# Moving the query projection of a fused attention layer two units ahead

## The chip, the cores and the metric

The kernel runs on the 8 cores of one Trainium2 chip. Every core runs the same program on its own data, and none talks to another. The metric is the device time in microseconds (us) of the slowest core; it is given as the median of several runs. The engines are named as the profile names them: PE is TensorE, whose weight loads stand apart as PEld, DVE is VectorE, ACT is ScalarE, POOL is GpSimd, and SP issues the loads.

## What is computed

The input is x of shape (4, 256, 512). The layer is: x = x + 0.5 ffn(norm(x)); x = x + attention(norm(x)); x = x + 0.5 ffn(norm(x)). The ffn is one 512 by 512 matrix with a low-rank addition, whose columns are normalised. The attention has 32 query heads and 8 key/value heads of width 128:

```
q = h @ Wq; k = h @ Wk; v = h @ Wv; g = k          # 4 query heads share one k, v
o_lin = gla_scan(softmax(q), softmax(k), v, log_sigmoid(g) / 16)   # gated linear attention
y = sliding_window_attn(rope(q), rope(k), v)       # windows of 64, this one and the one before
o = bfloat16(0.5 * y + 0.5 * o_lin) @ Wo
```

So each query head is used twice: rotated (for the window) and as a softmax over its 128 columns (for the linear part).

## The kernel before

Each core takes 128 rows of x (its OWN tile) and needs the 128 rows in front of them (its PAST tile) for keys and values. After a first part with the norms and the first ffn, a loop runs over 8 units. A unit is one key/value head with its 4 query heads. Behind the loop come the last output projections and the second ffn.

There is no scheduler: each engine has its instructions in an order that is written out by hand, and engines wait for each other by semaphores. One unit u goes like this.

- PE: `project_kv(u + 1)` (L313, in two parts), the turns of the rotated k (L365) and of the rotated q (L373), the scores (L390), the turns of the softmaxed q and k (L397, L403), a filler, the linear scores (L420), the turn of the gated k (L425), a filler, the raw k of the next unit (L336), the state (L432), a filler, the turns of the mixed scores (L441), and the two products that make the output of the heads (L449, L453). The fillers are the two halves of `project_q(u + 1)` (L309, `k` 0 and 1, then 2 and 3) and the heads of `output(u - 3)` (L345 and L347), since `LAG = 3`.
- DVE: copy the rotated k (L803), mask the scores (L836), make qg and kg (L845 to L857), `prepare_k(u + 1)` (L761), mask the linear scores (L869), mix both (L879), `max_q(u + 1)`, the cosine part of `rotate_q(u + 1)`, copy the turned mix (`copy_m`, L809), the sine part of `rotate_q`, `invert_k`, `sum_gates` (L797), `invert_q`.
- ACT: `open_gates(u)`, the copies of the last heads and of the turned q (L601, L618), `split_wo` (L498), `copy_kv(u + 1)` (L536), the exponentials of the scores (L633), `exp_k`, the copy of the gated k (L644), `bend_gates(u + 1)`, the state copies (L652, L653), `soften(u + 1)`, `exp_q(u + 1)` (L546).
- POOL: `widen_o(u - 1)`, `split_wo` (L943), `rope_k(u + 1)`, `rope_q(u + 1)` (L921), `scale_k`, `scale_q`.

All q projections go through one PSUM bank, `q_bank`. A new projection may begin only when the one before was rotated by DVE and exponentiated by ACT:

```
pe.wait_ge(q_rotated, u)
pe.wait_ge(q_exp, u)
pe.wait_ge(wq_in[u % QBUF], 16 * (u // QBUF + 1))
```

The tiles that q leaves behind (`rc_q`, `rs_q`, `es_q`, `nmax_q`, `esum_q`, `erec_q`) have two buffers each. Wq has two buffers too (`QBUF = 2`); SP loads the third share as soon as the first projection has read its own (L216), after `wkv` and ahead of `wo`, all in one queue. In unit 7 nothing is left to project; its fillers are the outputs of units 4, 5 and half of 6.

## Time and profile before

| what | us |
|---|---|
| median of 3 runs | 160.0 (159.71 to 160.37) |
| the profiled execution | 159.17 |
| its span on the slowest core (core 6) | 157.4 |
| spans of the 8 cores | 156.1 to 157.4 |
| PE busy in the span | 148.8 (95%) |
| DVE, ACT, POOL busy | 99.1, 99.3, 80.6 |

The span runs from the first to the last instruction of a core; the execution's own time is 1.8 us longer than the longest span. A PE row "x8" in the loop means eight instructions, since a float32 matmul is issued as two. The start of a matmul row lies up to 0.2 us ahead of the time at which the chain of waits counts it, since matmuls overlap.

### The profile page before, as it was taken

Reading aid. Unit: us, or ns where it says so; the run is one execution under the profiler, and the core shown is the slowest. Engines: PE = TensorE matmul, PEld = TensorE weight load, DVE = VectorE, ACT = ScalarE, POOL = GpSimd, SP = SyncE. Lnnn points to the kernel's source line nnn. Section 1 sums busy time; section 2 is a strip of 40 time slices with the busy share of each in tenths; the row PEclk is TensorE's granted clock in tenths of the full one; section 3 lists DMA queues with packets and bytes.
Section 4 is the critical chain, followed back from the end, with each engine's and each line's share of the span. In section 5 each row is a group of like instructions: output and inputs, shape, how many; then the busy total and the mean of one; then the engine's idle time right before and its main releaser. Section 6 shows DMA issues by size and latency. Waiting matters only on the chain.

```text
span 157.4 us, 2582 instructions; the slowest of 8 cores (156.1 to 157.4 us)
## 1 busy us (share of the span) xinstructions
PE 148.8 (95%) x718; PEld 109.3 (69%) x718; DVE 99.1 (63%) x321; ACT 99.3 (63%) x344; POOL 80.6 (51%) x82
## 2 busy tenths in 40 slices
PE   7999889599999999999999999999999999999992
PEld 7743437379558666965876887689678868687781
DVE  2567774431995597299549837962987699167541
ACT  3174221576869778976876887688678677972130
POOL 3013200353349943954895296559448952975100
PEclk9999999959999999999999999999999999999999
DMA  5999990299443758295475718363400610000001
GB/s 145 217 350 311 349 327 21 62 287 307 147 133 133 244 160 264 62 297 155 158 217 190 235 48 296 112 246 98 173 0 0 210 60 0 0 0 2 4 0 67
DMA packets 5102, 23.96 MB, mean 152 GB/s; under 512 B 576, under 2 KB 960, under 8 KB 3040
## 3 DMA queue, kind: packets, MB, share of 16 engines
q1 hardware_dynamic: 4752, 23.33, 46.6%
q10 hardware_dynamic: 336, 0.46, 1.1%
q8 instruction: 6, 0.10, 0.2%
q14 instruction: 8, 0.07, 0.2%
HBM read 23.53 MB, written 0.26 MB: 151 GB/s over the span
## 4 chain that ended last, share of the span: by engine, by line
PE 87%; DVE 5%; ACT 4%; issue 2%; POOL 1%; DVEq 0%; ACTq 0%; POOLq 0%
PE bank L324 19%; PE bank L309 15%; PE bank L420 5%; PE bank L259 5%; PE bank L390 5%; PE bank L345 4%; PE bank L453 4%; PE bank L449 4%; PE bank L347 4%; PE bank L273 4%; PE bank L372 2%; PE bank L475 2%; PE bank L284 2%; PE bank L397 2%; PE bank L441 1%
## 5 line engine op out<-in xcount | busy, mean ns | idle before, releaser
L943 POOL TENSOR_TENSOR wo_lo<-wo_raw,wo_hi 128x512 fp32r<-128x512 f32 x32 | 43.2, 1359 | 4.8 <-ACT wo_hi L498 4.6
L324 PE MATMUL bank<-wkv_raw,xT 128*128 128x256 f32 x128 | 31.7, 394 | 1.4 <-DVE rs_k L775 1.4
L309 PE MATMUL bank<-wq_raw,xT 128*128 128x512 f32 x64 | 30.2, 594 | 0.0
L324 PEld LDWEIGHTS bank<-wkv_raw,xT 128*128 128x128 f32 x128 | 24.5, 197 | 5.2 <-DVE rs_k L775 1.6
L921 POOL TENSOR_TENSOR rc_q<-rc_q,rs_q 128x512 f32<-128x512 f32 x8 | 10.2, 1270 | 30.0 <-DVE rs_q L757 30.0
L836 DVE CUSTOM_DVE_ANT_0 sc<-bank,cst 128x128 f32<-128x128 f32 x32 | 7.5, 288 | 21.2 <-PE bank L390 21.2
L498 ACT ACTIVATE wo_hi<-wo_raw 128x512 fp32r<-128x512 f32 x32 | 19.8, 625 | 0.0
L633 ACT ACTIVATE sc<-sc,scmin 128x128 f32<-128x128 f32 x32 | 12.5, 390 | 7.0 <-DVE scmin L836 7.0
L309 PEld LDWEIGHTS bank<-wq_raw,xT 128*128 128x128 f32 x64 | 10.9, 190 | 8.3 <-issue 7.6
L345 PE MATMUL bank<-wo_hi,o_r 128*128 128x512 f32 x32 | 15.5, 486 | 0.0
L926 POOL TENSOR_TENSOR rc_k<-rc_k,rs_k 128x256 f32<-128x256 f32 x8 | 5.8, 731 | 16.8 <-DVE rs_k L775 16.8
L546 ACT ACTIVATE es_q<-bank,nmax_q 128x128 f32<-128x128 f32 x32 | 11.3, 367 | 4.5 <-DVE rs_q L757 4.5
L347 PE MATMUL bank<-wo_lo,o_r 128*128 128x512 f32 x32 | 12.6, 394 | 0.0
L420 PEld LDWEIGHTS bank<-kg,qg 128*128 128x128 f32 x64 | 8.1, 191 | 2.8 <-DVE kg L857 2.5
L879 DVE SCALAR_TENSOR_TENSOR mix<-sc,srec,bank 128x128 f32<-128x128 f32 x32 | 9.0, 342 | 1.6 <-DVE bank L869 1.5
L449 PE MATMUL bank<-qg,state 128*128 128x256 f32 x32 | 8.5, 388 | 1.0 <-ACT state L653 1.0
L536 ACT ACTIVATE kv<-bank 128x512 f32<-128x512 f32 x8 | 4.8, 598 | 6.9 <-PE bank L324 6.8
L390 PEld LDWEIGHTS bank<-krT,qrT 128*128 128x128 f32 x64 | 8.3, 191 | 0.9 <-ACT qrT L618 0.5
L420 PE MATMUL bank<-kg,qg 128*128 128x64 f32 (+1 forms) x64 | 8.8, 280 | 0.1
L931 POOL TENSOR_TENSOR es_q<-es_q,erec_q 128x512 f32<-128x512 f32 x8 | 8.7, 1092 | 0.0
L390 PE MATMUL bank<-krT,qrT 128*128 128x128 f32 x64 | 8.4, 275 | 0.0
L566 ACT ACTIVATE lnk<-bank 128x256 f32<-128x256 f32 x8 | 3.1, 387 | 8.0 <-PE bank L336 8.0
(121 smaller groups left out, 315.1 us busy)
## 6 DMA issues: line engine op xcount, KB each, us to landing
wq_raw<-wq_dram SPq DMA_DIRECT2D x8, 1024.0 KB, 5.5
wo_raw<-wo_dram SPq DMA_DIRECT2D x8, 1024.0 KB, 6.0
wkv_raw<-wkv_dram SPq DMA_DIRECT2D x8, 512.0 KB, 6.2
effT<-fwT_dram SPq DMA_DIRECT2D x4, 256.0 KB, 7.6
cst<-consts_dram SPq DMA_DIRECT2D x1, 512.0 KB, 12.5
x<-xs_dram SPq DMA_DIRECT2D x1, 256.0 KB, 3.3
x<-xs_dram ACTq DMA_DIRECT2D x1, 256.0 KB, 7.6
mT<-mag_dram SPq DMA_DIRECT2D x1, 256.0 KB, 8.2
```

What stands on the lines that cost most here:

```text
L309: mm = pe.matmul(q_bank[:, :], xT[:, k, OWN, :], wq_raw[u % QBUF][:, k, :], start=first, stop=last)
L324: mm = pe.matmul(kv_made_in[:, t, :, :], xT[:, k, t, :], wkv_raw[u % 2][:, k, :], start=k == 0, stop=k == KT - 1)
L345: pe.matmul(out_bank[:, :], o_r[u % OBUF][:, h, :], wo_hi[u % OBUF][:, h, :], start=False, stop=False, skip_group_check=True)
L347: mm = pe.matmul(out_bank[:, :], o_r[u % OBUF][:, h, :], wo_lo[u % OBUF][:, h, :], start=False, stop=u == UNITS - 1 and h == GRP - 1, skip ...
L390: mm = pe.matmul(score_bank[:, r * P:(r + 1) * P], qrT[:, n, 2 * hp:2 * hp + 2, :].rearrange("p h t -> p (h t)"), krT[:, WIN_KEYS[n], :], ...
L420: mm = pe.matmul(lin_bank[:, r * P:r * P + LIN_COLS[n]], qg[:, n, 2 * hp:2 * hp + 2, :].rearrange("p h t -> p (h t)"), kg[:, LIN_KEYS[n]], ...
L449: pe.matmul(parts[n], state[:, n, :], qg[:, n, :, :], start=n == 0, stop=False, skip_group_check=True)
L498: act.activation(wo_hi[g % OBUF][:, h, :], wo_raw[g % 2][:, h, :], ACT.Copy).then_inc(wo_hi_made, 1)
L546: a = act.activation(es_q[u % 2][:, h, :], q_bank[:, h * D:(h + 1) * D], ACT.Exp, bias=nmax_q[u % 2][:, h:h + 1], accum_out=esum_q[u % 2][ ...
L633: a = act.activation(sc[:, r, :], sc[:, r, :], ACT.Exp, scale=-1.0, bias=scmin[:, r:r + 1], accum_out=ssum[:, r:r + 1])
L921: pool.tensor_tensor(rc_q[i][:, :, :], rc_q[i][:, :, :], rs_q[i][:, :, :], ALU.add).then_inc(q_roped, 1)
L943: pool.tensor_tensor(wo_lo[g % OBUF][:, h, :], wo_raw[g % 2][:, h, :], wo_hi[g % OBUF][:, h, :].bitcast(F32), ALU.subtract).then_inc(wo_lo ...
```

## The change

q of a unit is projected, its maximum taken and its rotation started two units ahead instead of one. Ahead of the loop PE now also projects q of unit 1: one half in front of `turn_kraw(0)`, one behind. In the loop, `project_q(u + 2)` stands where `project_q(u + 1)` stood. On ACT `exp_q(0)` moves ahead of `copy_kv(0)`, and `exp_q(u + 1)` from the end of unit u to a place right behind the copy of the turned q. On DVE `invert_q(u + 1)` moves from the end of the unit to a place behind `prepare_k(u + 1)`, the sine part of the rotation behind `sum_gates`, and `max_q(1)` and `rotate_q(1)` are done in unit 0. On POOL `rope_q(u + 1)` opens the unit, and `scale_q` goes ahead of `scale_k`. Unit 6 has no projection of q any more; it takes all of outputs 3 and 4. Unit 7 takes output 5 and three heads of output 6; the fourth stands behind the loop, followed by a new `keep_warm(3)`. The semaphore counts, the buffers and the loads' order on SP are unchanged.

```diff
--- before.py
+++ after.py
@@ -353,7 +353,9 @@
             turn_norm(1, PAST)
             project_q(0, range(KT // 2, KT))
             project_kv(0)
+            project_q(1, range(0, KT // 2))
             turn_kraw(0)
+            project_q(1, range(KT // 2, KT))
             project_kv(1, (OWN,))
             for u in range(UNITS):
                 last = u == UNITS - 1
@@ -375,7 +377,7 @@
                     project_kv(u + 1, (PAST,))
 
                 if last:
-                    output(u - 3, range(0, 2))
+                    output(u - 2, range(0, 2))
                     pe.wait_ge(eff_summed, 3)
                     pe.wait_ge(q_rotated, UNITS)
                     pe.wait_ge(q_exp, UNITS)
@@ -402,13 +404,17 @@
                 for t in range(HALVES):
                     i = pe.transpose(ks_in[:, t * P:(t + 1) * P], es_k[u % 2][:, t, :], ident)
                 i.then_inc(ks_turned, 1)
-                if not last:
-                    project_q(u + 1, range(0, KT // 2))
+                if u + 2 < UNITS:
+                    project_q(u + 2, range(0, KT // 2))
+                if u + 2 == UNITS:
+                    output(u - LAG)
+                    output(u - LAG + 1, range(0, 1))
+                elif not last:
                     if u >= LAG:
                         output(u - LAG, range(0, 1))
                 else:
-                    output(u - 3, range(2, GRP))
-                    output(u - 2, range(0, 2))
+                    output(u - 2, range(2, GRP))
+                    output(u - 1, range(0, 1))
 
                 pe.wait_ge(kg_made, u + 1)
                 pe.wait_ge(qg_made, u + 1)
@@ -423,25 +429,29 @@
                 mm.then_inc(lin_made, 1)
 
                 pe.transpose(k2_in, kg[:, K_PAST], ident).then_inc(k2_turned, 1)
-                if not last:
-                    project_q(u + 1, range(KT // 2, KT))
+                if u + 2 < UNITS:
+                    project_q(u + 2, range(KT // 2, KT))
+                if u + 2 == UNITS:
+                    output(u - LAG + 1, range(1, GRP - 1))
+                if not last:
                     turn_kraw(u + 1)
                 else:
-                    output(u - 2, range(2, 3))
+                    output(u - 1, range(1, 2))
                 pe.wait_ge(k2_copied, u + 1)
                 pe.matmul(state_in, k2[:, :], kv[u % 2][:, PAST, 1, :], start=True, stop=True).then_inc(state_made, 1)
                 if last:
-                    output(u - 2, range(3, GRP))
-                    output(u - 1, range(0, 2))
-                elif u >= LAG:
+                    output(u - 1, range(2, GRP - 1))
+                elif LAG <= u and u + 2 < UNITS:
                     output(u - LAG, range(1, GRP - 1))
 
                 for r in range(ROWS):
                     pe.wait_ge(mixed, u * ROWS + r + 1)
                     i = pe.transpose(turn_bank[:, r * P:(r + 1) * P], mix[:, r, :], ident)
                 i.then_inc(m_turned, 1)
-                if LAG <= u and not last:
+                if LAG <= u and u + 2 < UNITS:
                     output(u - LAG, range(GRP - 1, GRP))
+                elif u + 2 == UNITS:
+                    output(u - LAG + 1, range(GRP - 1, GRP))
 
                 pe.wait_ge(state_copied, u + 1)
                 parts = [lin_bank[:, n * QW // NB:(n + 1) * QW // NB] for n in range(NB)]
@@ -453,7 +463,8 @@
                     mm = pe.matmul(parts[n], values, mT[:, 2 * n:2 * n + 2, :], start=False, stop=True,
                                    skip_group_check=True)
                 mm.then_inc(pv_made, 1)
-            output(UNITS - 2, range(2, GRP))
+            output(UNITS - 2, range(GRP - 1, GRP))
+            keep_warm(3, kv_bank)
             for part, half in enumerate(HEAD_HALVES):
                 output(UNITS - 1, range(GRP)[half], part)
             keep_warm(3, kv_bank)
@@ -602,8 +613,8 @@
                                lin_bank[:, :].rearrange("p (n h t) -> p h n t", n=NB, h=GRP)[:, heads, :, :],
                                ACT.Copy, scale=0.5).then_inc(o_copied, 1)
 
+            exp_q(0)
             copy_kv(0)
-            exp_q(0)
             bend_gates(0)
             exp_k(0)
             soften(0)
@@ -621,6 +632,7 @@
                 if last:
                     copy_o(u - 1)
                 if not last:
+                    exp_q(u + 1)
                     split_wo(u, 0)
                 if not last:
                     copy_kv(u + 1)
@@ -655,7 +667,6 @@
                     split_wo(u, 3)
                 if not last:
                     soften(u + 1)
-                    exp_q(u + 1)
 
             for half in HEAD_HALVES:
                 copy_o(UNITS - 1, half)
@@ -814,6 +825,7 @@
             invert_q(0)
             invert_k(0)
             sum_gates(0)
+            max_q(1)
             for u in range(UNITS):
                 last = u == UNITS - 1
                 if 1 <= u <= KT:
@@ -830,6 +842,8 @@
                                           ALU.add).then_inc(eff_summed, 1)
 
                 copy_kr(u)
+                if u == 0:
+                    rotate_q(1)
                 dve.wait_ge(scored, u + 1)
                 dve.nop(nofuse=True)
                 for r in range(ROWS):
@@ -859,6 +873,7 @@
 
                 if not last:
                     prepare_k(u + 1)
+                    invert_q(u + 1)
 
                 dve.wait_ge(e_made, u + 1)
                 dve.reciprocal(srec[:, :], ssum[:, :]).then_inc(e_recip, 1)
@@ -878,15 +893,15 @@
                 for r in range(ROWS):
                     dve.scalar_tensor_tensor(out=mix[:, r, :], in0=sc[:, r, :], scalar=srec[:, r:r + 1],
                                              in1=lin_in[:, r, :], op0=ALU.mult, op1=ALU.add).then_inc(mixed, 1)
-                if not last:
-                    max_q(u + 1)
-                    rotate_q(u + 1, (0,))
+                if u + 2 < UNITS:
+                    max_q(u + 2)
+                    rotate_q(u + 2, (0,))
                 copy_m(u)
                 if not last:
-                    rotate_q(u + 1, (1,))
                     invert_k(u + 1)
                     sum_gates(u + 1)
-                    invert_q(u + 1)
+                if u + 2 < UNITS:
+                    rotate_q(u + 2, (1,))
             dve.wait_ge(col_summed, 1)
             for k in range(KT):
                 dve.scalar_tensor_tensor(out=effT[:, k, :], in0=q_bank[:, :], scalar=-1.0 / HID, in1=effT[:, k, :],
@@ -959,6 +974,8 @@
             scale_k(0)
             for u in range(UNITS):
                 last = u == UNITS - 1
+                if not last:
+                    rope_q(u + 1)
                 if u >= 1:
                     widen_o(u - 1)
                 split_wo(u, 0)
@@ -970,10 +987,9 @@
                     split_wo(u, 3)
                 if not last:
                     split_wo(u, 2)
-                    rope_q(u + 1)
+                    scale_q(u + 1)
                     scale_k(u + 1)
                     split_wo(u, 3)
-                    scale_q(u + 1)
             for part, half in enumerate(HEAD_HALVES):
                 widen_o(UNITS - 1, half, part)
```

## Rows read from the trace of the kernel before

**Rows 1.** The page, busy time of each engine

```profile
PE 148.8 (95%) x718; PEld 109.3 (69%) x718; DVE 99.1 (63%) x321; ACT 99.3 (63%) x344; POOL 80.6 (51%) x82
```

**Rows 2.** The cores: span and mean granted clock

```profile
core 1: 157.1 us, clock 1.000
```

**Rows 3.** Two stretches: length, busy PE PEld DVE ACT POOL, clock, DMA, GB/s

```profile
32.00:36.00 4.00, 4.00 (x14) 3.24 (x15) 1.07 (x3) 2.97 (x12) 2.18 (x3) 0.57 1.00 281
...
119.45:134.02 14.57, 14.56 (x79) 11.22 (x77) 11.43 (x37) 11.09 (x43) 10.00 (x10) 1.00 0.22 73
```

**Rows 4.** The chain of waits, unit 4: start, time, what

```profile
75.77 1.73 PE bank L324 x8
...
80.78 0.44 PE bank L397 x4
...
81.43 1.72 PE bank L309 x4
83.15 0.23 PE bank L345
```

**Rows 5.** Timeline of core 6 on PE: start, time, instructions, [idle before]

```profile
30.05 0.44 PE L336 MATMUL bank<-cst,kv 128*128 128x128 f32 x2 [0.69 <-ACT kv L536]
31.86 3.47 PE L324 MATMUL bank<-wkv_raw,xT 128*128 128x256 f32 x8 [1.37 <-DVE rs_k L775]
...
37.76 1.05 PE L390 MATMUL bank<-krT,qrT 128*128 128x128 f32 x8
```

**Rows 6.** The same stretch of core 6 on DVE and ACT

```profile
27.15 0.74 DVE L757 TENSOR_TENSOR rs_q<-bank,cst 128x256 f32<-128x256 f32 x2
...
29.89 0.36 ACT L546 ACTIVATE es_q<-bank,nmax_q 128x128 f32<-128x128 f32 x1
...
33.58 0.69 DVE L797 TENSOR_TENSOR_SCAN G<-bank,lnk 128x256 f32<-128x256 f32 x1 [0.65 <-ACT lnk L574]
```

**Rows 7.** Timeline of core 1 on PE, the same stretch

```profile
30.86 0.44 PE L336 MATMUL bank<-cst,kv 128*128 128x128 f32 x2 [0.69 <-ACT kv L536]
...
37.64 1.05 PE L390 MATMUL bank<-krT,qrT 128*128 128x128 f32 x8
```

**Rows 8.** Core 1, the third load of Wq: issue and time to landing

```profile
L217 SPq DMA_DIRECT2D wq_raw<-wq_dram x1: 430/430/430, 30.6 to 30.6; - x1
DMA to landing us min/median/max: 9.4/9.4/9.4
```

**Rows 9.** Timeline of core 6, units 0 to 1, DVE and PE

```profile
48.98 0.18 DVE L783 RECIPROCAL erec_q<-esum_q 128x4 f32<-128x4 f32 x1 [0.98 <-ACT es_q L546]
...
59.96 0.68 DVE L809 COPY mT<-bank 128x512 f32<-128x512 f32 x1
...
60.69 0.70 PE L453 MATMUL bank<-mT,vmix 128*128 128x256 f32 x2
```

**Rows 10.** Timeline of core 6, unit 4, ACT

```profile
81.89 0.40 ACT L633 ACTIVATE sc<-sc,scmin 128x128 f32<-128x128 f32 x1 [0.85 <-DVE scmin L836]
```

**Rows 11.** Timeline of core 6, unit 6 and the start of 7

```profile
129.30 1.12 DVE L879 SCALAR_TENSOR_TENSOR mix<-sc,srec,bank 128x128 f32<-128x128 f32 x4 [0.21 <-DVE bank L869]
...
132.12 1.02 PE L449 MATMUL bank<-qg,state 128*128 128x256 f32 x4
...
134.62 0.66 PE L372 MATMUL bank<-cst,rc_q 128*128 128x128 f32 x4 [0.19 <-POOL rc_q L921]
```

**Rows 12.** Timeline of core 6, unit 7

```profile
136.90 1.05 PE L390 MATMUL bank<-krT,qrT 128*128 128x128 f32 x8
...
139.88 0.28 DVE L857 SCALAR_TENSOR_TENSOR kg<-dec,bank 128x128 f32<-128x128 f32 x1
...
141.67 0.26 ACT L644 ACTIVATE k<-bank 128x128 f32<-128x128 f32 x1
...
142.33 1.12 DVE L879 SCALAR_TENSOR_TENSOR mix<-sc,srec,bank 128x128 f32<-128x128 f32 x4 [0.21 <-DVE bank L869]
...
145.09 0.70 PE L453 MATMUL bank<-mT,vmix 128*128 128x256 f32 x2
```

## The prediction

> **What bounds the kernel now.** I read the busy times first: PE is busy for 148.8 of 157.4 us, no other engine for more than 100 [rows 1]. Then the stretches of single units: unit 6 is 14.57 us long and PE is busy for 14.56 of it [rows 3]. The chain of waits is a chain of PE lines there, and it gives the prices that the sum needs [rows 4]: half a projection of q 1.72 us, one part of `project_kv` 1.73, four turns 0.44 (0.11 each), and a half of an output head 0.23, so 0.46 a head. Moving work between units that are full gains nothing. A gain needs places where PE waits or runs slowly, and there are three.
>
> First, the start. On core 6 PE ends `project_kv(0)` at 29.36 (30.05 - 0.69), idles 0.69 and 1.37 us, and then runs eight instructions of `project_kv(1)` in 3.47 us [rows 5], which take 1.73 later [rows 4]: the granted clock was 0.57 of full from 32 to 36 us [rows 3], so 1.2 instead of 2.4 GHz for most of it, right behind the two waits. Core 1 has the same two waits and no such fall; from its L336 to L390 it needs 6.78 us against 7.71 on core 6 [rows 5, 7]. Core 1 has a span of 157.1 all the same [rows 2], since its PE warmed up later and all that follows is 0.8 us behind. Second, in units 0 to 2, which have no outputs as fillers, L453 waits for the copy of the turned mix (59.96 + 0.68 = 60.64, L453 at 60.69) [rows 9]. Third, the turns of q in unit 7 wait for `rope_q` until 134.62 [rows 11].
>
> PE's busy time hides the first: by it, the start has only 2.06 us of idle time to fill. The Trainium skill ("Trainium Kernel Development and Optimization", Performance Expectations) calls matmul busy time a bad metric for how near a kernel is to its limit and prefers the share of the weight loads, here 69% [rows 1]. By the busy time alone, 3.44 us of projection moved into 2.06 us of idle time would lengthen the start by 1.4; the rows give a shorter one, below. The rows decide.
>
> **The start, priced.** From the end of `project_kv(0)` to the scores of unit 0, PE now has half a projection of q, the raw k's two turns, the other half, `project_kv(1)` in two parts, and six turns between them: 2 x 1.72 + 2 x 1.73 + 8 x 0.11 = 7.8 us. Before it took 8.40 on core 6 and 7.47 on core 1 (0.69 before L336, then 7.71 and 6.78). I count 7.8, if nothing in it waits:
> - `exp_q(0)` can start when q is rotated (27.15 + 0.74 = 27.89), four heads at 0.34 (29.89 to 31.26 before, 0.36 a row with overlap) [rows 6] end at 29.3: just in time for PE at 29.36 and for `copy_kv(0)`. Bounds 0 to 0.2.
> - `sum_gates` ended at 34.27 [rows 6]. The turn of raw k comes 1.1 us later than before, but ACT has already done its 1.4 us of exponentials, so the sum ends near 34.5; PE arrives at 34.8. Hidden, with 0.3 to spare.
> - With no idle stretch left there, the clock has no reason of the kind seen to fall.
> So core 6: -0.6; core 1: +0.3. What matters is that this time contains 3.44 us of work that unit 6 no longer has.
>
> **Third load of Wq.** `project_q(2)` now stands in unit 0. On core 1 the load is issued at 30.6 and lands 9.4 us later, at 40.0 [rows 8]. PE wants it 1.55 us behind the start of the scores (scores 0.89, six turns 0.66), at 30.17 + 7.8 + 1.55 = 39.5. So 0.5 late. The linear scores behind it wait for DVE until about then anyway, and DVE's chain sets the unit's end; bounds 0.1 to 0.5, I take 0.3 on core 1. On core 6 the same load landed 7.6 us after its issue, in time. The order of the loads is the same, so nothing else competes more.
>
> **Units 0 to 5.** The fillers have the same length. DVE gets `invert_q` between `prepare_k` and the mix; in units 0 to 2 DVE's chain ends in L453, and the reciprocal costs 0.1 to 0.18 of it (0.18 long, its successor starts 0.1 later) [rows 9]: 3 x 0.1 = +0.3. In units 3 to 5 L453 comes later than DVE's copy by 0.6, and it is hidden. `exp_q(u + 1)`, 1.37 us on ACT, now stands ahead of `split_wo` and `copy_kv`. Its cover: ACT waits 0.85 before the exponentials of the scores [rows 10], 0.16 before `copy_kv`, and gets to the turned q about 0.5 earlier because `open_gates` no longer stands behind `exp_q`; together 1.5. Cost 0; if the 0.5 does not come, the exponentials are 0.4 late, and DVE wants their sums only 1.1 us after they are ready: still 0. POOL waits 30 us for rotations in all; `rope_q` first in the unit delays `widen_o` by at most 1.3, and its heads are used two units later. The sine part behind `sum_gates` makes the gates 0.7 earlier; nobody waits for them. SP: `load_wq(g)` is issued earlier, which can only help.
>
> **Unit 6.** Gone: 3.44 of projection. Come: four heads more (8 x 0.23 = 1.86). On paper -1.58. But the mix sets a new wait. The filler before the linear scores is 2.33 (five heads) instead of 2.19, so they move by 0.14, and DVE's chain by 0.1: the mix ends near 130.5 (before 129.30 + 1.12 = 130.42) [rows 11]. PE has done its two heads, the raw k and the state by 129.8 and now waits some 0.4 for the mixed scores; turns until 130.75, one head until 131.2. L449 then starts at 131.17 instead of 132.12 [rows 11]: -0.95. Bounds -0.5 (the state copy 0.4 later) to -1.4 (the wait were nil). The gates of unit 7 are summed near 133.0, when PE gets there (1.90 behind L449, as before, at 133.07).
>
> **Unit 7.** `rope_q(7)` was done long ago, so the turns of q follow the turns of k at once, 0.23 after 133.07, at 133.3: -1.32 against 134.62, of which 0.37 is the wait. From the scores on [rows 12], relative to L390 (136.90): kg is ready at +3.26, and PE, with three heads as fillers instead of four, is there before it: L420 no earlier than now. The copy of the gated k at +4.77 stands behind ACT's `split_wo`, unchanged. The mix ends at +6.55 (143.45). Before, PE got to the turns of the mix at +6.8 and ended them at +7.4, behind two heads more; now it waits for the mix and ends at +6.8. So L453 at +7.6 instead of +8.19: -0.55, bounds -0.3 to -0.9. Taking out three heads (1.4) gives back less than half of it.
>
> **The end.** Output 7 waits for `copy_o` and `widen_o`, about 0.95 behind L453's end; one head and three warm-up products (0.46 + 0.66) fill that. -0.1, bounds -0.2 to +0.2.
>
> **Sum.** Core 6: -0.6 + 0.3 - 0.95 - 0.37 - 0.55 - 0.1 = -2.3, span 155.1. Core 1: +0.3 + 0.3 + 0.3 - 1.97 = -1.1, span 156.0. The slowest core is then one of core 1's kind. With 1.8 us around the span: 157.8, against 159.17 in the profiled execution, -1.4. The median stands 0.8 above that execution, so 160.0 - 1.4 = 158.6.
>
> **Rivals.**
> - A, the forecast, 158.6; alone it ranges from 158.1 to 159.1. Chance 0.48.
> - B, the late cores gain as much as core 6 (the load is in time, and the median's slowest core is one that has the clock fall): 160.0 - 2.3 = 157.7. For it: the fall is on four of the eight cores, and the median is above the execution that I read. Chance 0.2.
> - C, the fillers taken from units 6 and 7 come back as waits (state copy, mix, sum of the gates): the 1.5 of unit 6 and 7 without the `rope_q` wait falls to 0.5, 159.6. Chance 0.11.
> - D, the shorter fillers let the clock fall in unit 6 or 7. One such stretch cost 1.74 us (3.47 - 1.73) [rows 4, 5]: 160.3. Against it: single waits of 0.5 and 0.7 us elsewhere passed without one. Chance 0.11.
> - E, slower: ACT. `exp_q(u + 1)` now waits for the rotation in front of `copy_kv`, `split_wo` and the exponentials. If it ends more than 1.1 us later than I think, the sums of the exponentials come late to DVE, whose chain is the bound of units 0 to 2, and `project_q(u + 2)` waits for `q_exp` as well. Each 0.4 us beyond that in seven units is 2.8: 161.4. It decides from a cover of 1.5 that shrinks to 0.2. Against it: the rotation ends in the unit before. Chance 0.1.
> That the change does not do what it says has little room: the waits on `q_rotated` and `q_exp` for the later projection are met two units early.
>
> Less than 0.5%, 0.8 us, can't be told from no change. Faster by more: A almost whole (0.46), B, and a little of C: 0.68. Slower: E and a part of D: 0.11. Same: 0.21. Range 157.3 to 160.3: it takes in B with a margin and D.
>
> **What would show it.** After: PE without idle time from 29 to 35 us and no clock below full there on any core; L390 of unit 0 near 37.2 on core 6; a wait of PE for the third share of Wq on core 1 in unit 0; L453 in units 0 to 2 still behind L809; idle time of 0.4 us ahead of L441 in units 6 and 7; no wait for L921. It would be wrong if ACT's idle time ahead of L633 were gone, if PE waited for ACT's `exp_q` ahead of L309, or if the clock fell in unit 6.

## The result, and the profile after

The changed kernel takes **158.47 us** (median of 6 runs, 157.91 to 159.27) against 160.02 for the kernel before on the same chip; the ratio is 0.9894, with a 95% interval of 0.9858 to 0.9930. The forecast was 158.6 in a range of 157.3 to 160.3. The profiled execution took 158.39 us (159.17 before). In some executions of the runs below one die ran at a lower clock (one of the kernel before took 182 us); they are left out of all ratios and counts.

The page of the kernel after, its span and busy times, to be held against [rows 1]:

```profile
span 156.6 us, 2594 instructions; the slowest of 8 cores (155.6 to 156.6 us)
PE 149.4 (95%) x724; PEld 109.9 (70%) x724; DVE 101.5 (65%) x321; ACT 99.0 (63%) x344; POOL 80.7 (52%) x82
```

PE's share has not moved. It could not have told of a gain: before, it counted instructions at half clock as busy, too.

So I divided the timeline of PE into stages, from one scores instruction (L390 before, L392 after) to the next. Within a kernel each stage is the same on all cores to 0.02 us, with the exceptions that the table or the text names.

| Stage, us | before | after | change | forecast |
|---|---|---|---|---|
| end of `project_kv(0)` to scores 0, cores 0, 1, 3, 5 | 7.46 | 8.07 | +0.61 | +0.3 |
| the same, cores 2, 4, 6, 7 | 8.39 | 8.07 | -0.32 | -0.6 |
| unit 0 (core 2 after: 14.43) | 14.06 | 14.31 | +0.25 | +0.1, or +0.4 with a late load |
| units 1 and 2, each | 13.96 | 14.02 | +0.06 | +0.1 |
| units 3 to 5, each | 14.56 | 14.56 | 0.00 | 0 |
| unit 6 and the start of 7 | 13.50 | 12.00 | -1.50 | -0.95 - 0.37 = -1.32 |
| unit 7, scores to L453 / L463 | 8.18 | 7.71 | -0.47 | -0.55 |
| from there to the last small products | 5.71 | 5.71 | 0.00 | -0.1 |

The stages give -1.9 on the four cores that had the fall of the clock and -1.0 on the others; the median gained 1.55. The two profiled executions differ by only 0.78, which is scatter of the time ahead of the change: the common code up to the end of `project_kv(0)` took 28.96 to 30.18 us over the cores in the one and 29.63 to 30.52 in the other. Such a pair can't be used to size a change of 1 us; the stages can. They also give the median's gain. The experiments below brought 31 executions of the kernel before with the spans of all cores. A core with the fall of the clock can be told in them by a mean clock of 0.989, as on the four cores of the profile (0.998 or more without it). Take 1.9 us off the spans of these cores and 1.0 off the others, and the median of the slowest core's span falls by 1.6.

**The start.** PE on core 0 of the kernel after (start, time, instructions, [idle before <- releaser]), against [rows 5, 7]:

```profile
28.63 1.89 PE L324 MATMUL bank<-wkv_raw,xT 128*128 128x256 f32 x8
30.75 1.96 PE L309 MATMUL bank<-wq_raw,xT 128*128 128x512 f32 x4 [0.24 <-issue]
32.55 0.38 PE L336 MATMUL bank<-cst,kv 128*128 128x128 f32 x2
32.77 1.88 PE L309 MATMUL bank<-wq_raw,xT 128*128 128x512 f32 x4
34.48 1.89 PE L324 MATMUL bank<-wkv_raw,xT 128*128 128x256 f32 x8
...
38.60 1.05 PE L392 MATMUL bank<-krT,qrT 128*128 128x128 f32 x8
40.56 1.95 PE L309 MATMUL bank<-wq_raw,xT 128*128 128x512 f32 x4 [0.25 <-DMA wq_raw<-wq_dram]
```

The waits of 0.69 and 1.37 us are filled, and the eight instructions of `project_kv(1)` take 1.72 us (34.48 to about 36.21) on every core. The stretch from 32 to 36 us shows it (length, busy PE PEld DVE ACT POOL, clock, DMA, GB/s):

```profile
32.00:36.00 4.00, 4.00 (x16) 2.45 (x14) 1.91 (x8) 2.18 (x9) 2.30 (x3) 1.00 0.98 236
```

In [rows 3] the clock of that stretch is 0.57, with PE as "busy" as here. A new wait of 0.24 stands ahead of the first L309, and one of 0.25 for the third load of Wq. DVE and ACT show what the first one is:

```profile
28.31 0.75 DVE L768 TENSOR_TENSOR rs_q<-bank,cst 128x256 f32<-128x256 f32 x2
29.15 0.37 ACT L557 ACTIVATE es_q<-bank,nmax_q 128x128 f32<-128x128 f32 x1 [3.17 <-DVE rs_q L768]
...
30.44 0.21 ACT L557 ACTIVATION_READ_ACCUMULATOR es_q<-bank,nmax_q 128x1 f32 x1
30.55 0.60 ACT L547 ACTIVATE kv<-bank 128x512 f32<-128x512 f32 x1
```

The four exponentials of `exp_q(0)` end at 30.65, while PE ended `project_kv(0)` at 30.52 and starts again at 30.75. I had them end 0.06 before PE; they end 0.13 behind it.

**Units 6 and 7.** PE and DVE on core 0, against [rows 11, 12]:

```profile
124.64 1.05 PE L392 MATMUL bank<-krT,qrT 128*128 128x128 f32 x8
130.60 1.12 DVE L894 SCALAR_TENSOR_TENSOR mix<-sc,srec,bank 128x128 f32<-128x128 f32 x4 [0.21 <-DVE bank L884]
131.00 1.10 PE L449 MATMUL bank<-cst,mix 128*128 128x128 f32 x4
132.42 1.02 PE L459 MATMUL bank<-qg,state 128*128 128x256 f32 x4
134.16 0.30 PE L367 MATMUL bank<-cst,rc_k 128*128 128x128 f32 x1
134.41 0.60 PE L374 MATMUL bank<-cst,rc_q 128*128 128x128 f32 x4
136.64 1.05 PE L392 MATMUL bank<-krT,qrT 128*128 128x128 f32 x8
139.95 1.16 PE L426 MATMUL bank<-kg,qg 128*128 128x64 f32 x8 [0.21 <-DVE kg L871]
142.51 1.06 PE L449 MATMUL bank<-cst,mix 128*128 128x128 f32 x4
144.35 0.70 PE L463 MATMUL bank<-mT,vmix 128*128 128x256 f32 x2
```

Two lines of the kernel before, core 6, that the distances below start from or end at:

```profile
123.40 1.05 PE L390 MATMUL bank<-krT,qrT 128*128 128x128 f32 x8
134.02 0.30 PE L365 MATMUL bank<-cst,rc_k 128*128 128x128 f32 x1
```

L449 of unit 6 takes 1.10 for the same four turns that take 0.60 where nothing holds them: its four instructions follow DVE's four of the mix, one by one. So PE waits there, as forecast, though partly inside the group. The product with the state stands 7.78 behind the scores (8.72 before, 132.12 - 123.40): -0.94 for a forecast of -0.95. The turns of q are at +9.77 (before +11.22) and wait for nobody.

### The profile page after: what moved, and what is told of

Its sections match the earlier page's. It is cut to its first block, busy times and chain, and to the rows that moved or that the text cites. A ratio compares the mean times of both kernels' runs of the same rounds, so it can differ in the third digit from the quotient of the medians.

```text
span 156.6 us, 2594 instructions; the slowest of 8 cores (155.6 to 156.6 us)
## 1 busy us (share of the span) xinstructions
PE 149.4 (95%) x724; PEld 109.9 (70%) x724; DVE 101.5 (65%) x321; ACT 99.0 (63%) x344; POOL 80.7 (52%) x82
## 4 chain that ended last, share of the span: by engine, by line
PE 75%; DMA 12%; DVE 4%; ACT 4%; issue 1%; SPq 1%; DVEq 0%
PE bank L324 15%; PE bank L309 14%; DMA wq_raw<-wq_dram 6%; DMA effT<-fwT_dram 6%; PE bank L463 5%; PE bank L426 5%; PE bank L345 4%; PE bank L347 4%; PE bank L392 4%; PE bank L459 3%; PE bank L259 3%; PE bank L486 2%; PE bank L449 2%; PE bank L374 2%; PE bank L399 2%
## 5 line engine op out<-in xcount | busy, mean ns | idle before, releaser
L958 POOL TENSOR_TENSOR wo_lo<-wo_raw,wo_hi 128x512 fp32r<-128x512 f32 x32 | 40.5, 1278 | 14.7 <-ACT wo_hi L509 14.5
L309 PE MATMUL bank<-wq_raw,xT 128*128 128x512 f32 x64 | 30.4, 597 | 0.5 <-DMA wq_raw<-wq_dram 0.3
L324 PE MATMUL bank<-wkv_raw,xT 128*128 128x256 f32 x128 | 30.1, 379 | 0.0
L324 PEld LDWEIGHTS bank<-wkv_raw,xT 128*128 128x128 f32 x128 | 23.8, 190 | 3.8 <-issue 1.0
L936 POOL TENSOR_TENSOR rc_q<-rc_q,rs_q 128x512 f32<-128x512 f32 x8 | 12.9, 1608 | 14.0 <-DVE rs_q L768 14.0
L309 PEld LDWEIGHTS bank<-wq_raw,xT 128*128 128x128 f32 x64 | 10.9, 190 | 9.4 <-issue 8.7
L392 PEld LDWEIGHTS bank<-krT,qrT 128*128 128x128 f32 x64 | 8.4, 192 | 0.8 <-ACT qrT L629 0.2
L273 PE MATMUL bank<-ones 128*128 128x128 f32 x40 | 7.7, 365 | 1.0 <-POOL ones L925 1.0
L952 POOL TENSOR_TENSOR es_k<-es_k,erec_k 128x256 f32<-128x256 f32 x8 | 4.9, 614 | 6.9 <-DVE erec_k L800 6.8
L392 PE MATMUL bank<-krT,qrT 128*128 128x128 f32 x64 | 8.4, 275 | 0.0
```

The source lines that it names most:

```text
L309: mm = pe.matmul(q_bank[:, :], xT[:, k, OWN, :], wq_raw[u % QBUF][:, k, :], start=first, stop=last)
L324: mm = pe.matmul(kv_made_in[:, t, :, :], xT[:, k, t, :], wkv_raw[u % 2][:, k, :], start=k == 0, stop=k == KT - 1)
L392: mm = pe.matmul(score_bank[:, r * P:(r + 1) * P], qrT[:, n, 2 * hp:2 * hp + 2, :].rearrange("p h t -> p (h t)"), krT[:, WIN_KEYS[n], :], ...
L936: pool.tensor_tensor(rc_q[i][:, :, :], rc_q[i][:, :, :], rs_q[i][:, :, :], ALU.add).then_inc(q_roped, 1)
L958: pool.tensor_tensor(wo_lo[g % OBUF][:, h, :], wo_raw[g % 2][:, h, :], wo_hi[g % OBUF][:, h, :].bitcast(F32), ALU.subtract).then_inc(wo_lo ...
```

## The experiments

Ratios are to the kernel before, run beside each experiment (its medians were 159.9 to 160.3). The stages are those of the table.

**1. Only the fall of the clock taken away.** The kernel before, with its two waits at the start filled by products of ones.

```diff
             project_kv(0)
+            keep_warm(3, score_bank)
             turn_kraw(0)
+            keep_warm(6, score_bank)
             project_kv(1, (OWN,))
```

> The kernel before, with nine products of the matrix of ones (128x128) added at the start: three behind project_kv(0) and six behind turn_kraw(0), into a bank that is free there. They fill the two waits of 0.69 and 1.37 us with PE work and compute nothing. Theory (the fall of the clock at 32 to 36 us comes from these two waits, and the slowest core is as often one that warmed up late as one with this fall): from the end of project_kv(0) to the scores of unit 0 every core takes 7.5 us (before: 8.4 on four cores, 7.46 on the other four), no granted clock below 0.95 there; the cores' maximum and the median move little, 159.4 to 160.0, since the late cores (157.1) have nothing to gain. Rival (the fall is set by something else, a limit on power or the loads that run then): the fall stays on some cores and they still take 8.4 us.

Measured: 159.34 us, ratio 0.9948 [0.9931, 0.9966]. The start takes 7.46 on all eight cores and no other stage moves. PE on core 6:

```profile
30.08 0.83 PE L273 MATMUL bank<-ones 128*128 128x128 f32 x6
30.93 0.44 PE L336 MATMUL bank<-cst,kv 128*128 128x128 f32 x2
31.20 1.50 PE L273 MATMUL bank<-ones 128*128 128x128 f32 x12
32.73 1.99 PE L324 MATMUL bank<-wkv_raw,xT 128*128 128x256 f32 x8
35.29 0.30 PE L367 MATMUL bank<-cst,rc_k 128*128 128x128 f32 x1 [0.56 <-DVE G L799]
```

The eight instructions take 1.99 instead of 3.47 [rows 5]. So the fall comes with the idle PE, and not with the loads that run then, which are the same. Of the 1.48 saved here, 0.56 goes into a wait for the sums of the gates, which the cores without a fall had before as well; 0.93 is left on each core that had the fall, and 0.8 in the median. That contradicts my prediction, by which cores without a fall bound the median, and what I expected here: those cores gain nothing from this edit. The 31 executions of the kernel before show why. The slowest core was one with the fall in 23 of them, and 0.93 off the cores with the fall lowers the median of the slowest by 0.6, inside the interval of this ratio (0.5 to 1.1 us).

**2. The reciprocal of the sums at the end of DVE's unit again**, in the changed kernel.

```diff
                     prepare_k(u + 1)
-                    invert_q(u + 1)
...
                     sum_gates(u + 1)
+                    invert_q(u + 1)
```

> The changed kernel with one part undone: invert_q(u + 1) stands at the end of DVE's unit again, behind sum_gates and ahead of the sine part of the rotation, instead of between prepare_k and the mix. Theory (0.07 us of units 1 and 2 and part of the 0.25 of unit 0 is this reciprocal in DVE's chain): scores to scores of unit 1 and 2 go from 14.02 back to 13.95, unit 0 from 14.31 to 14.24, units 3 to 5 stay at 14.56; median 0.1 to 0.3 under the changed kernel, 158.3. Rival (the longer units come from the sums of the exponentials, which ACT makes later since exp_q stands ahead of them): units 1 and 2 stay at 14.02. POOL scales q only behind this reciprocal, so scale_k comes about 1 us later; if that is late for PE, units grow by that.

Measured: 158.44 us, ratio 0.9887 [0.9867, 0.9908]; units 0 to 2 take 14.24 (14.40 on one core with a late load of Wq), 13.96 and 13.96. So the reciprocal costs 0.07 in each of them and explains units 1 and 2 whole. In the time 0.2 us can't be resolved. Of unit 0's +0.25 it leaves 0.18.

**3. The exponentials of q back at the end of ACT's unit**: those of unit u + 2 right behind the work that unit u does for its successor's gates.

```diff
+                if u == 0:
+                    exp_q(1)
                 if not last:
-                    exp_q(u + 1)
                     split_wo(u, 0)
...
                     soften(u + 1)
+                if u + 2 < UNITS:
+                    exp_q(u + 2)
```

> The changed kernel with one part undone: exp_q for unit u + 2 stands at the end of ACT's unit u, behind soften, as in the kernel before (there u + 1); exp_q(1) alone keeps its place in unit 0. Theory (the 1.37 us of exp_q ahead of split_wo and copy_kv are hidden in the changed kernel, so moving them costs or gains nothing there): units 1 to 5 stay at 14.02 and 14.56, but open_gates then stands behind exp_q, which waits for the sine part: the gates come about 1.4 us later, the turned q is copied later, still in time; the time within 0.3 us of the changed kernel, 158.2 to 158.8. Rival (ACT is a bound in the changed kernel): units 0 to 2 get shorter by 0.2 or more each. Opposite rival (ACT gets late for the copy of the turned q): units get longer by up to 0.5 each, 161.

Measured: 160.71 us, ratio 1.0028 [0.9997, 1.0059]. Units 0 to 2 take 14.77, 14.51, 14.51, units 3 to 5 14.82 each, unit 6 12.11: 2.3 more in all, as the time shows (160.7 against 158.5). Of the expected outcomes it is the last that came about, a late copy of the turned q. PE on core 0, start of unit 1:

```profile
49.99 1.89 PE L324 MATMUL bank<-wkv_raw,xT 128*128 128x256 f32 x8
52.17 1.16 PE L392 MATMUL bank<-krT,qrT 128*128 128x128 f32 x8 [0.29 <-ACT qrT L629]
```

At the end of the unit the exponentials stand ahead of the decays and of the copy of the turned q (L629), and they wait for a rotation whose sine part now stands behind `sum_gates`. The scores then wait for that copy. On core 7, whose load of Wq was late in unit 0, unit 0 took 15.35. So the early place of `exp_q` is part of what makes the change pay: without it the whole gain is gone.

**4. A shorter warm-up** (`WARM_UP = 8` instead of 13), to see whether the time of PE's warm-up sets which core is slowest.

> The changed kernel with WARM_UP = 8 instead of 13, so five products of ones fewer at the very start. Theory (which core is slowest is decided at the start: PE runs its 13 warm-up products at half clock until the clock rises, at a time that differs by core, and on late cores the first real product waits behind them): the end of project_kv(0), now 29.63 to 30.52, comes at 29.3 to 29.7 on all cores, and the slowest core gains 0.5 to 0.9: median 157.7. Rival (fewer products make the clock rise later, and the first real products run at half clock): project_kv(0) ends as late or later, 158.5 or more.

Measured: 158.77 us, ratio 0.9903 [0.9877, 0.9928]; `project_kv(0)` ends at 29.48 to 30.25 and the loop is unchanged. The first small products start earlier, but then new waits for a load (up to 1.4 us) and for DVE (up to 1.0) eat it. The wait that I expected to shrink did not, the theory found no support, and what scatters the end of `project_kv(0)` over the cores stays open.

**5. `copy_kv(0)` ahead of `exp_q(0)` on ACT**: a larger wait of PE at the start.

```diff
-            exp_q(0)
             copy_kv(0)
+            exp_q(0)
```

> The changed kernel with one part undone: copy_kv(0) stands ahead of exp_q(0) on ACT again. Theory (the start absorbs the extra projection only because the exponentials of q(0) stand in the time in which ACT waits for k and v): PE must wait for exp_q(0), which now begins behind the copy: it waits about 2.0 us at project_q(1) instead of 0.24, the start goes from 8.07 to about 9.9 us, and the clock may fall behind the wait on some cores (one more 0.5 to 1.5 there); median 160.3. Rival (the order on ACT does not matter, since the chain over raw k and the gates sets the scores of unit 0): start below 8.4, 158.5.

Measured: 161.5 us is the lowest of five (then 161.8, and three of 179), so there is no ratio; the trace of the one with 161.5 is read. PE on core 7, and the stretch from 32 to 36:

```profile
32.04 3.60 PE L309 MATMUL bank<-wq_raw,xT 128*128 128x512 f32 x4 [2.13 <-issue]
...
32.00:36.00 4.00, 3.96 (x7) 1.81 (x8) 0.44 (x3) 0.10 (x1) 1.72 (x2) 0.58 0.94 244
```

All cores wait 2.13 us; on core 7 the four instructions behind the wait take 3.60 at a clock of 0.58. On cores 3, 4 and 5 the clock falls inside them (2.46 to 2.76, the other cores 1.96). On these four cores the start takes 11.6 to 11.7 instead of 9.97. Two things follow. PE's second half of q(1) waits for `exp_q(0)`: 9.97 - 8.07 = 1.90, the difference of the waits (2.13 - 0.23). And a wait brings the fall back, on four cores, but not the four of the kernel before's profile.

**6. Less filler in unit 6**: the four heads of output 4 moved on to unit 7.

```diff
                 if last:
-                    output(u - 2, range(0, 2))
+                    output(u - 3, range(0, 2))
...
                 if u + 2 == UNITS:
-                    output(u - LAG)
-                    output(u - LAG + 1, range(0, 1))
+                    output(u - LAG, range(0, 2))
...
-                    output(u - 2, range(2, GRP))
+                    output(u - 3, range(2, GRP))
+                    output(u - 2)
                     output(u - 1, range(0, 1))
```

The two later calls of unit 6 shrink to the last two heads of output 3.

> The changed kernel with the four heads of output 4 moved from unit 6 to unit 7, so unit 6 has four heads as fillers and unit 7 eleven. Theory (units 6 and 7 are bound by DVE's chain over the masks and the mix, with room for fillers of 0.3 and 0.7 us only; every head above that costs its 0.46 us): unit 6 gets shorter by 0.3 to 0.6, unit 7 longer by 1.1 to 1.5; in sum +0.5 to +1.2, median 159.3. Rival (PE's work is all that counts, and it does not change): the same time, 158.5.

Measured: 159.75 us, ratio 0.9989 [0.9964, 1.0014]. Unit 6 takes 11.96 (-0.04), unit 7 9.10 (+1.39). The whole gain is gone. PE on core 0 in unit 6:

```profile
124.54 1.05 PE L392 MATMUL bank<-krT,qrT 128*128 128x128 f32 x8
127.86 1.16 PE L426 MATMUL bank<-kg,qg 128*128 128x64 f32 x8 [0.67 <-DVE kg L871]
130.91 1.10 PE L449 MATMUL bank<-cst,mix 128*128 128x128 f32 x4 [0.88 <-DVE mix L894]
```

Four heads, 1.86 us, left this part. PE waits 0.67 and 0.88 in their place, and the turns of the mix start at +6.37 behind the scores instead of +6.36. DVE's mix is the limit of unit 6, and the heads stood in idle time. It is also why 3.44 us of projection less did not shorten the unit by 3.44: 1.86 us of heads took its place, which cost nothing there and 1.4 in unit 7 if left there.

**7. DVE copies the turned mix ahead of the next q's maximum and rotation** in units 0 to 2 (on top of 2). The chain that ends these units is the mix, PE's turns, DVE's copy, L463; in it DVE does 1.2 us for another unit.

```diff
+                if u < LAG:
+                    copy_m(u)
                 if u + 2 < UNITS:
...
                     rotate_q(u + 2, (0,))
-                copy_m(u)
+                if u >= LAG:
+                    copy_m(u)
```

> The changed kernel with invert_q at the end of DVE's unit (as in e2_invert_late) and, in units 0 to 2, the copy of the turned mix ahead of max_q and the cosine part instead of behind them. Theory (in units 0 to 2 L463 waits for this copy, while L459 waits for the state copy): L463 now follows L459 without a wait, so these units get shorter by 0.2 to 0.45 each, bounded by ACT's state copy: 13.95 to 13.5 to 13.75; median 157.6. Rival (the rotation then comes late for ACT's exp_q and for rope_q): the gain is eaten by a wait at L309 or L392.

Measured: 157.31 us, ratio 0.9836 [0.9782, 0.9890]; units 0 to 2 take 14.02, 13.65, 13.65, so 0.2 to 0.3 less each than in 2. What is left is a wait of the product with the state for ACT (core 1, unit 1):

```profile
60.05 1.13 PE L459 MATMUL bank<-qg,state 128*128 128x256 f32 x4 [0.30 <-ACT state L665]
```

On core 5 unit 0 took 14.86, because the third load of Wq came late:

```profile
40.75 1.95 PE L309 MATMUL bank<-wq_raw,xT 128*128 128x512 f32 x4 [1.13 <-DMA wq_raw<-wq_dram]
```

**8. The state ahead of the next k, on PE and on ACT**, in units 0 to 2 (on top of 7).

```diff
-                if not last:
+                if LAG <= u and not last:
                     turn_kraw(u + 1)
...
                 pe.matmul(state_in, ...).then_inc(state_made, 1)
+                if u < LAG:
+                    turn_kraw(u + 1)
```

On ACT `bend_gates(u + 1)` goes behind the copies of the state in the same units.

> As e7_copy_m_first, and in units 0 to 2 PE multiplies the state (L441) ahead of the turn of raw k, and ACT copies the state ahead of bend_gates. Theory (with the copy of the mix early, ACT's state copy behind bend_gates is what PE waits for next): L459 follows the turns of the mix at once; units 0 to 2 take about 13.2 to 13.4 us each; the gates of the next unit come 0.7 later, with 1.9 to spare; median 157.0. Rival (the gates are late: PE waits for them at the turns of k): no gain over e7_copy_m_first or a loss.

Measured: **155.95 us**, ratio 0.9754 [0.9711, 0.9797]; units 0 to 2 take 13.57, 13.27, 13.27. Run once more, beside the runs of 9:

> e8_state_first once more, beside e10_best: 155.6 to 156.2. If the 2.6 us under the changed kernel was noise of one chip, it would not come again.

156.12 us, ratio 0.9747 [0.9728, 0.9766]. This beats both kernels. The end of unit 1 on core 4 (PE, then DVE; L451 turns the mix here, L465 uses it):

```profile
57.37 0.38 PE L441 MATMUL bank<-kv,k 128*128 128x128 f32 x2
57.59 0.38 PE L336 MATMUL bank<-cst,kv 128*128 128x128 f32 x2
57.80 0.83 PE L451 MATMUL bank<-cst,mix 128*128 128x128 f32 x4
58.47 1.03 PE L461 MATMUL bank<-qg,state 128*128 128x256 f32 x4
59.42 0.70 PE L465 MATMUL bank<-mT,vmix 128*128 128x256 f32 x2
...
58.67 0.69 DVE L825 COPY mT<-bank 128x512 f32<-128x512 f32 x1 [0.42 <-PE bank L451]
```

DVE now waits for PE ahead of the copy, where before it came to it late, and PE goes on without a gap. The stretch from 40 to 120 us on core 6, first the kernel after, then this one:

```profile
40.00:120.00 80.00, 78.55 (x403) 59.27 (x402) 59.24 (x213) 62.18 (x224) 53.96 (x52) 1.00 0.56 174
```

```profile
40.00:120.00 80.00, 79.79 (x413) 61.13 (x413) 61.14 (x215) 63.49 (x231) 54.37 (x52) 1.00 0.56 171
```

In these 80 us PE is busy for 1.24 us more, and it gets further.

**9. The third load of Wq ahead of the third load of Wkv** on SP, in the changed kernel.

```diff
             for g in range(KVH):
-                if g + 2 < KVH:
+                if g == 0:
+                    load_wq(g + 2)
+                    load_wkv(g + 2)
+                elif g + 2 < KVH:
                     load_wkv(g + 2)
```

> The changed kernel with two loads of SP swapped: the third share of Wq, which waits only for the projection of q(0), ahead of the third share of Wkv, which waits for project_kv(0). Theory (the third share of Wq is late for project_q(2) on some cores, because its issue stands behind a load that waits 4 us longer; the lateness is hidden up to some 0.3 us and costs the rest): it is issued near 26 instead of 30 us and lands by 34; no core waits for it at L309; unit 0 takes 14.31 on all cores; the median gains 0 to 0.3, 158.3. Rival (it competes with the loads of Wq(1) and Wo(0), which are still under way, and makes those late): project_q(1) or the first split of Wo waits, no gain or a loss.

Measured: 158.32 us, ratio 0.9888 [0.9864, 0.9912]. The load is issued at 26.1 to 27.1 instead of 30.0 to 30.9, lands 4.7 to 6.8 us later, and no core waits for it. Unit 0 still takes 14.31 to 14.33. Beside it on the same chip ran the changed kernel itself:

> The changed kernel once more, beside e9_wq_first, for their ratio: 158.0 to 158.8, spans 155.5 to 157.0, start 8.07 on all cores.

158.08 us, ratio 0.9870 [0.9847, 0.9893]. So in the time the swap brings nothing that can be resolved. It takes away the waits, and with them the longer ones that cost something (next section). The same swap on top of 8:

> e8_state_first with the loads swapped as in e9_wq_first. Theory (nothing in units 0 to 5 but PE's own work and DVE's chain is left): unit 0 13.57, units 1 and 2 13.27 on all cores; median 155.4 to 155.9. Rival (the swapped load costs elsewhere): 156.0 or more.

156.17 us, ratio 0.9746 [0.9722, 0.9769], the same as 8 alone, and no stage differs from 8. I had expected up to 0.5 less.

## Why the prediction came out, and where it did not

- **The fall of the clock** is gone, as forecast, and it was tied to the waits: filling them in the old kernel removes it (1), a new wait brings it back (5). The term was mis-sized: the new start is 8.07, not 7.8, hence -0.32 and +0.61 instead of -0.6 and +0.3. The missing 0.27 is the wait for `exp_q(0)`, 0.23, which I had bounded by 0 to 0.2 and taken as 0. On core 0 the rotation ends (29.06) 1.46 ahead of PE's `project_kv(0)`, as it did before (27.89 to 29.36); then come 0.09 until ACT starts, 1.50 for the four heads with their last read (I had counted 1.4), and 0.10 until PE goes on. Experiment 5 shows PE waiting on them.
- **The third load of Wq.** The waits of PE are 0.25 on core 0, 0.37 on core 6 and 0.70 on core 2, none on the five others, core 1 among them, where I had put 0.3: which core gets the load late changes from one execution to the next. I also priced it wrongly. The linear scores behind it wait for DVE anyway, so that waits of 0.25 and 0.37 cost nothing and the one of 0.70 cost 0.12 (14.43 for 14.31). Longer waits of the same kind cost more in the experiments: 0.67 cost 0.16 (core 5 in 2), 0.87 cost 0.58 (core 7 in 3), 1.13 cost 0.84 (core 5 in 7), and in 3 and 7 that core was the slowest or level with it. Waits above 0.5 stood on only 4 of the 72 cores profiled with this order of loads, so the median shows little of them, and experiment 9, which removes all waits, gains nothing that can be resolved.
- **Units 0 to 2.** DVE's chain did end them, L463 came behind its copy, and the reciprocal lay in it with 0.07 instead of 0.1 (2). I took that chain as given. Experiments 7 and 8 show that its order was free: there were another 2.0 us in it (158.08 to 156.12, run side by side), about as much as the change brought. Unit 0's other 0.18 is not explained. In it the scaled k is ready 3.61 behind the scores, against 3.43 before, and ahead of the first read of DVE's score minimum there is a pause that neither the kernel before nor the later units show (DVE on core 1):

```profile
39.42 0.29 DVE L850 CUSTOM_DVE_ANT_0 sc<-bank,cst 128x128 f32<-128x128 f32 x1 [1.56 <-PE bank L392]
39.91 0.08 DVE L850 DVE_READ_ACCUMULATOR2_ANT scmin<- 128x1 f32 x1 [0.20 <-issue]
```

  Its length fits (0.20 for 0.18), and it is in unit 0 of experiments 2, 7, 8 and 9 too; its cause stays open.
- **ACT's cover** held, as far as I had reckoned: in units 1 to 6 the wait of 0.85 ahead of the exponentials of the scores is 0.18, where I had 0.2 left. In unit 0 it is nil. Over the eight units this idle time fell from 7.0 us to 2.3:

```profile
L645 ACT ACTIVATE sc<-sc,scmin 128x128 f32<-128x128 f32 x32 | 12.5, 393 | 2.3 <-DVE scmin L850 2.3
```

  E did not come about, because `exp_q` moved together with the rotation. Experiment 3 shows what an ACT that is late costs, though at another place than E put it (the copy of the turned q, not the sums for DVE): 160.7. Two of the signs that I had named as speaking against the forecast came about in small: this idle time gone in unit 0, and PE waiting 0.24 for `exp_q` ahead of L309.
- **Units 6 and 7.** -1.50 for -1.32. The step up to the product with the state hit (-0.94 for -0.95), and the gap behind the turns of k fell by 0.36 (0.47 from L366 to L372, 0.11 from L368 to L374) for 0.37. What I missed is that the turns of k come 1.74 behind the product with the state (132.42 to 134.16) where I had copied 1.90 from before. Unit 7 brought 0.47 for 0.55. That fillers there pay only down to DVE's mix is what experiment 6 shows (rival C, on a small scale).
- **The end**: 0.0 for -0.1.
- **The slowest core.** This step failed. From the one profiled execution I let a core without the fall bound the median. Experiment 1 puts 0.8 of the gain, half of it, on the fall alone. With the measured stages the two kinds gain 1.9 and 1.0, and the median's 1.55 lies between them. My own gains for the two kinds, 2.3 and 1.1, taken off the same 31 executions give 1.8, not the 1.4 that I forecast. So rival B was half right: cores with the fall counted, but they gain 1.9 and not its 2.3, which would be 158.1.
- **What cancelled.** On a core of core 1's kind I had +0.3 for the start, +0.3 for the load, +0.3 for units 0 to 2 and -1.97 behind them, -1.1 in all; measured were +0.61, nothing, +0.39 and -1.97. The start, 0.3 too cheap, and the load, 0.3 too dear, cancelled, as did unit 6 and the two stages behind it. The gains that I had for both kinds were too large (2.3 and 1.1 for 1.9 and 1.0), and taking a core without the fall for the slowest one made the forecast gain too small. These two cancelled as well. That the number came out within 0.15 us is in part luck.
- **D** did not occur: PE's clock is 0.998 or higher on every core after, also behind the short waits of unit 6.

## What to carry to other kernels

Fill waits that come close behind each other on TensorE with work that is needed anyway: here that removed the waits and the slow instructions behind them, and the busy share showed neither. Take fillers out of a unit only down to the next wait (here DVE's mix), and leave the others where they stand in idle time. In a unit that ends in a chain over three engines, ask of each instruction between two links whether it belongs to this unit: moving such work behind the chain took the ratio from 0.987 to 0.975, about as much again as the change had brought, and each move showed the next wait.

## What the runs showed of the hardware that I had not expected

Which cores the clock falls on changes from one execution to the next, though all of them have the same two waits to 0.01 us in the profile. Behind 0.69 + 1.37 us it fell on four of eight cores in the profiled execution, and on one to seven in the 31 executions, on every core in at least 11 of them. Behind 2.13 us in experiment 5 it fell on four again, only two of them the same. In the ten executions of the changed kernel it fell on none. The instructions ran at about half rate in both (3.47 for 1.99, 3.60 for 1.96, most of it at 1.2 instead of 2.4 GHz).

DVE and POOL slow each other. `rope_q` now opens POOL's unit and meets the DVE operations on the matrix of the ffn (L834 scales it, L841 sums it). Groups of the kernel after, then one such meeting on core 0:

```profile
L936 POOL TENSOR_TENSOR rc_q<-rc_q,rs_q 128x512 f32<-128x512 f32 x8 | 12.9, 1608 | 14.0 <-DVE rs_q L768 14.0
L834 DVE TENSOR_TENSOR effT<-effT,colscale 128x512 f32<-128x512 f32 x4 | 4.5, 1132 | 0.0
...
63.19 1.16 DVE L834 TENSOR_TENSOR effT<-effT,colscale 128x512 f32<-128x512 f32 x1
63.76 1.72 POOL L936 TENSOR_TENSOR rc_q<-rc_q,rs_q 128x512 f32<-128x512 f32 x1
```

The same two operations took 1270 and 749 ns in the kernel before. There DVE's scaling met `split_wo` instead (core 6):

```profile
63.02 0.75 DVE L822 TENSOR_TENSOR effT<-effT,colscale 128x512 f32<-128x512 f32 x1
63.18 1.73 POOL L943 TENSOR_TENSOR wo_lo<-wo_raw,wo_hi 128x512 fp32r<-128x512 f32 x1
```

These two POOL operations, `rope_q` and `split_wo`, take 1.27 us in both kernels unless they begin beside one of these DVE operations; then they take 1.72. DVE operations that read PSUM, such as the mix, leave them at 1.27. So POOL's price was there before, on another instruction (and DVE's operation, which had begun first, took its usual 0.75); POOL's busy time has hardly moved (80.6 and 80.7). What is new is the +0.38 us of DVE. The Trainium skill ("GPSIMD Engine Reference", 1. Specifications) says that GpSimd shares its SBUF interfaces with VectorE and contends with instructions of it that have two SBUF inputs; DVE's operation here has two. The trace agrees. It cost nothing here: units 3 to 5, which have these meetings, take 14.56 as before.

The same load of Wq landed 7.0 to 9.9 us after its issue on the different cores of one execution, and 4.7 to 6.8 when issued 4 us earlier. In experiment 7 it took 10.4 on the core that waited 1.13.
